# A decoder layer with MLA, cross attention and top-2 experts: softmax weights divided before their transposes, expert tiles from two tables with a scatter by token, no dense part

### What is the reference?

```
x = layernorm(x + mla(x))          # x: (16, 128, 256); 16 heads, latent of 64 for keys and values, 64 rope columns, causal
x = layernorm(x + xattn(x, ctx))   # 32 query heads, 8 groups of keys and values
x = layernorm(x + ffn(x))          # 8 experts of 256 columns, top 2

# mla, its end:
attn = softmax(where(causal, scores * scale, min))       # 16 sequences x 16 heads of 128 x 128
out = einsum('bhqk,bkhd->bqhd', attn, v).reshape(...) @ wo

# ffn:
top_vals, top_idx = top_k(x_flat @ w_router, 2)
probs = softmax(top_vals)
h = square(relu(einsum('nc,ecd->ned', x_flat, w_fc)))
y = einsum('ned,edc->nec', h, w_proj)
out = einsum('nec,ne->nc', y, w_tok)                     # w_tok holds probs at top_idx, 0 elsewhere
```

### Which lines change?

In the first attention the maximum is written negated and enters the exponential as its bias, per head, and the exponential accumulates the row sums (the scale has moved into the query's norm weights). GpSimd multiplies the weights with the reciprocals of the sums ahead of their transposes. The values product then keeps the 64 columns of values stationary and moves the transposed weights of two heads at a time, and its result is in the layout that the projection wants, so the transposes of the output and the division by VectorE are gone.

All 16 sequences are routed through tables: one of the first 12 sequences (31 tiles), one of the last 4 (15 tiles). The tables hold a number that names the token and which of its two choices it is; from it each tile gets the rows to gather and the rows of the output to scatter to. Each tile's product is scattered by an indirect DMA on GpSimd in place of a plain store, rows are read with plain DMAs, and the last scaling of a row is on ScalarE. The dense part is gone. The order of all calls is new on every engine.

```diff
-TC = 2
-PAIRS = TC // 2
-NA = B - TC
-NT = (TOPK * NA * S + E * (S - 1)) // S
+GROUPS = ((0, 12), (12, B))
+FIRST = [0]
+for lo, hi in GROUPS:
+    FIRST.append(FIRST[-1] + (TOPK * (hi - lo) * S + E * (S - 1)) // S)
+NT = FIRST[-1]
+NTG = max(b - a for a, b in zip(FIRST, FIRST[1:]))
 REG = B * S
-NG, NR = 4, 4
+NG, NY, NR, RB = 6, 4, 4, 2
...
-        ids_hbm = nc.dram_tensor("ids_hbm", (E * REG, 1), U32).ap()
-        y_hbm = nc.dram_tensor("y_hbm", (NT * S, D), F32).ap()
+        ids_hbm = nc.dram_tensor("ids_hbm", (2 * E * REG, 1), U32).ap()
+        y_hbm = nc.dram_tensor("y_hbm", (2 * REG + NT * S, D), F32).ap()
...
-            def load_table():
-                sp.wait_ge(d_id, 16 * 2 * NA)
-                sp.dma_start(idq, ids_hbm.rearrange("(q p) a -> q (p a)", p=128)).then_inc(d_tab, 16)
-
-            def tile_store(t):
-                sp.wait_ge(t_y, t + 1)
-                sp.dma_start(y_hbm[t * S:(t + 1) * S], ysb[t % 3]).then_inc(d_y[t % 3], 16)
...
+            def load_table(g):
+                sp.wait_ge(d_id[g], 16 * TOPK * (GROUPS[g][1] - GROUPS[g][0]))
+                if g > 0:
+                    sp.wait_ge(t_tab, 2 * g)
+                sp.dma_start(idq[:], ids_hbm[g * E * REG:(g + 1) * E * REG].rearrange("(q p) a -> q (p a)", p=128))\
+                  .then_inc(d_tab, 16)
...
+                if i - GROUPS[group_of(i)][0] < NR:
+                    for m in range(NY):
+                        sp.wait_ge(d_y[m], 16 * len(range(m, FIRST[group_of(i) + 1], NY)))
+                sp.dma_start(yrow[:, k], y_hbm[0:2 * REG].rearrange("(a i p) d -> i p a d", a=2, p=128)[i]).then_inc(c_x[k], 16)
...
-                    last = pe.matmul(ob[:, j * 65:(j + 1) * 65], PTa[:, n % 2, j * 128:(j + 1) * 128], kv[:],
+                for a in range(2):
+                    last = pe.matmul(ob[64 * a:64 * a + 64, 0:256], kv[:],
+                                     PTa[:, n % 2, :].rearrange("p (k a t) -> p a k t", k=2, a=2)[:, a],
                                      start=True, stop=True)
                 last.then_inc(p_pv, 1)
-
-            def mla_out_T(i, n):
-                have(pe, v_o, i, NCA, n + 1)
-                for k in range(2):
-                    last = pe.transpose(ob[:, k * 128:(k + 1) * 128],
-                                        Oa[:, 2 * k:2 * k + 2, :].rearrange("p h c -> p (h c)"), ident[:])
-                last.then_inc(p_oT, 1)
...
-            def hidden(b, e):
-                u = b * E + e
-                if u == 0:
-                    pe.wait_ge(wf_lo, WF_PARTS)
-                    pe.wait_ge(t_sq, NT)
-                if e == 0:
-                    pe.wait_ge(f_lo, (b + 1) * KT_D)
-                for m in range(2):
-                    if u > 0:
-                        pe.wait_ge(f_r, 2 * (u - 1) + m + 1)
-                    terms = []
-                    for k in range(KT_D):
-                        w, ts = slice(m * 128, (m + 1) * 128), slice(b * 256, (b + 1) * 256)
-                        terms += [(wfch[:, k, e, w], x2Th[:, k, ts]), (wfcl[:, k, e, w], x2Th[:, k, ts]),
-                                  (wfch[:, k, e, w], x2Tl[:, k, ts])]
-                    split_matmul(sa[m][:, 0:256], terms).then_inc(f_h, 1)
-
-            def project(b, e):
-                u = b * E + e
-                pe.wait_ge(f_sq, 2 * u + 2)
-                if u < 2:
-                    pe.wait_ge(t_y, NT)
+            def token_ids(g):
+                pe.wait_ge(t_tab, 2 * g + 2)
+                if g == 0:
+                    pe.wait_ge(a_pT, B * NCA)
                 else:
-                    pe.wait_ge(f_ac, 2 * (u - 1))
-                for t in range(2):
-                    ts = slice(t * 128, (t + 1) * 128)
-                    terms = []
-                    for k in range(KT_D):
-                        terms += [(h2h[:, u % 2, k, ts], wpjh[:, e, k, :]), (h2h[:, u % 2, k, ts], wpjl[:, e, k, :]),
-                                  (h2l[:, u % 2, k, ts], wpjh[:, e, k, :])]
-                    last = split_matmul((qb, ob)[u % 2][:, t * D:(t + 1) * D], terms)
-                last.then_inc(f_y, 1)
+                    pe.wait_ge(r_bs, B // BATCH)
+                n = FIRST[g + 1] - FIRST[g]
+                pe.matmul((sa[0], mb)[g][:, 0:n], idf[:], pick[:, 0:n], start=True, stop=True).then_inc(t_ids, 1)
...
+            route_logits(15)
+            route_count(15)
+            token_ids(0)
             tile_T(0)
...
-                have(act, g_sub, i, NCA, n + 1)
-                act.activation(Pa[:, n % 2, :], Pa[:, n % 2, :], ACT.Exp, scale=MLA_SCALE).then_inc(a_ex, 1)
+                have(act, v_mx, i, NCA, n + 1)
+                for j in range(HC):
+                    head = Pa[:, n % 2, j * 128:(j + 1) * 128]
+                    act.activation(head, head, ACT.Exp, bias=nmx[:, n % 2, j:j + 1],
+                                   accum_out=sums[:, n % 2, j:j + 1]).then_inc(a_ex, 1)
...
-                have(act, p_oT, i, NCA, n + 1)
+                have(act, p_pv, i, NCA, n + 1)
...
+            def row_norm(i):
+                k = i % NR
+                act.wait_ge(c_sh, i // RB + 1)
+                if i >= NR:
+                    act.wait_ge(c_out[k], 16 * (i // NR))
...
+                act.activation(orow[:, k, :], yrow[:, k, 0, :], ACT.Identity, bias=shc[:, k:k + 1], scale=rsc[:, k:k + 1]).then_inc(c_o, 1)
...
+                dve.tensor_reduce(nmx[:, n % 2, :], masked, AX.X, ALU.max, negate=True).then_inc(v_mx, 1)
+
+            def mla_sums_reciprocal(i, n):
+                have(dve, a_ex, i, NCA * HC, (n + 1) * HC)
+                dve.reciprocal(rec[:, n % 2, :], sums[:, n % 2, :]).then_inc(v_rc, 1)
...
-            def mla_out_norm(i, n):
-                have(dve, p_pv, i, NCA, n + 1)
-                if n > 0:
-                    have(dve, v_o, i, NCA, n)
-                else:
-                    freed(dve, v_o, i, NCA, NCA)
-                o = ob[:, 0:HC * 65].rearrange("p (h c) -> p h c", h=HC)
-                dve.reciprocal(rec[:].unsqueeze(2), o[:, :, KL:KL + 1]).then_inc(v_rc, 1)
-                have(dve, v_rc, i, NCA, n + 1)
-                dve.tensor_tensor(Oa[:], o[:, :, 0:KL], rec[:].unsqueeze(2).to_broadcast([128, HC, KL]), ALU.mult)\
-                   .then_inc(v_o, 1)
...
+            def token_ids_take(g):
+                dve.wait_ge(t_ids, g + 1)
+                lo, hi = FIRST[g], FIRST[g + 1]
+                n, c = hi - lo, 7 * g
+                z = (sa[0], mb)[g][:, 0:n]
+                pad, val, off, big, two = (slotv[:, k, 0:n] for k in range(5))
+                dve.tensor_scalar(pad, z, 0.0, padto[:], ALU.is_equal, ALU.mult).then_inc(t_w, 1)
+                dve.scalar_tensor_tensor(off, z, 0.0, rows128[:, lo:hi], ALU.is_equal, ALU.mult).then_inc(t_w, 1)
+                dve.wait_ge(t_w, c + 1)
+                dve.scalar_tensor_tensor(val, z, -1.0, pad, ALU.add, ALU.add).then_inc(t_w, 1)
+                dve.wait_ge(t_w, c + 3)
+                dve.tensor_scalar(big, val, float(REG), -float(REG), ALU.is_ge, ALU.mult).then_inc(t_w, 1)
+                dve.tensor_scalar(two, val, float(2 * REG), -float(REG), ALU.is_ge, ALU.mult).then_inc(t_w, 1)
+                dve.tensor_tensor(dst[:, lo:hi], val, off, ALU.add).then_inc(t_w, 1)
+                dve.wait_ge(t_w, c + 5)
+                dve.tensor_tensor(big, big, two, ALU.add).then_inc(t_w, 1)
+                dve.wait_ge(t_w, c + 7)
+                dve.tensor_tensor(src[:, lo:hi], val, big, ALU.add).then_inc(t_idu, 1)
...
-            def accumulate(b, e):
-                u = b * E + e
-                if e == 0:
-                    dve.wait_ge(f_ld[b], 16)
-                    dve.wait_ge(f_v, 11)
-                dve.wait_ge(f_y, u + 1)
-                for t in range(2):
-                    if e > 0:
-                        dve.wait_ge(f_ac, 2 * (u - 1) + t + 1)
-                    dve.scalar_tensor_tensor(acc[:, 2 * b + t, :], (qb, ob)[u % 2][:, t * D:(t + 1) * D],
-                                             wt[:, 2 * b + t, e:e + 1], (x2c if e == 0 else acc)[:, 2 * b + t, :],
-                                             ALU.mult, ALU.add).then_inc(f_ac, 1)
...
             def row_add(i):
-                dve.wait_ge(c_x[i % 2], 16 * (i // 2 + 1))
-                if i == 0:
-                    dve.wait_ge(f_v, 3)
-                dve.wait_ge(c_g[i % NR], 32 * (i // NR + 1))
-                dve.scalar_tensor_tensor(xrow[i % 2], g1[:, i % NR, :], pr[:, i, 0:1], xrow[i % 2], ALU.mult, ALU.add).then_inc(c_a, 1)
+                k = i % NR
+                dve.wait_ge(c_x[k], 32 * (i // NR + 1))
+                dve.wait_ge(f_v, 3 * group_of(i) + 3)
+                dve.scalar_tensor_tensor(xrow[:, k, :], yrow[:, k, 0, :], pr[:, i, 0:1], xrow[:, k, :], ALU.mult, ALU.add).then_inc(c_a, 1)
                 dve.wait_ge(c_a, 2 * i + 1)
```

(179 more changed lines are left out.)

1241 lines of the change are left out of this document (580 added, 661 removed).

### What does the profiler show before the change?

One profiled execution on the slowest core, in us unless ns is written; L12 is line 12 of the kernel. 1 busy time (PEld: TensorE's weight loads), 2 busy tenths in 40 slices (PEclk: granted clock), 3 DMA queues, 4 the chain that ended last, 5 costly groups with the idle time before them and its releaser, 6 DMA issues.

```text
span 842.0 us, 16684 instructions
## 1 busy us (share of the span) xinstructions
PE 710.8 (84%) x5500; PEld 608.5 (72%) x5500; DVE 606.0 (72%) x1454; ACT 410.9 (49%) x971; POOL 477.0 (57%) x652
## 2 busy tenths in 40 slices
PE   2768999999998998999899899989987779998500
PEld 2546788888886887888798788878865458888500
DVE  1425688888896887889798788969879744544754
ACT  0413347566563655556465555636457435665200
POOL 0014557667566666657666665757568544424684
PEclk9959999999998999999999999989998759999855
DMA  8420000000000100101000010000000023431243
GB/s 311 178 113 7 21 2 20 8 21 27 2 28 0 27 13 15 28 1 28 1 28 21 8 27 2 28 1 21 10 13 20 11 80 116 123 108 51 87 149 97
DMA packets 34708, 38.97 MB, mean 46 GB/s; under 512 B 7777, under 2 KB 31713, under 8 KB 33985
## 3 DMA queue, kind: packets, MB, share of 16 engines
q1 hardware_dynamic: 30704, 29.63, 10.7%
q0 software_dynamic: 3920, 8.28, 3.7%
HBM read 29.03 MB, written 8.86 MB: 45 GB/s over the span
## 4 chain that ended last, share of the span: by engine, by line
PE 57%; DVE 14%; POOL 10%; issue 10%; ACT 4%; DMA 3%; another core or an unknown queue 0%; SPq 0%; POOLq 0%; DVEq 0%; ACTq 0%
PE qb L668 6%; PE ob L668 6%; PE sa L708 5%; PE sa L668 5%; PE ob L729 5%; PE sx L798 5%; PE mb L668 3%; PE xo L808 3%; PE qb L697 3%; PE sa L715 3%; PE sx L788 3%; POOL Px L2535 3%; POOL ids_hbm L2476 2%; PE mb L776 2%; PE ob L736 2%
## 5 line engine op out<-in xcount | busy, mean ns | idle before, releaser
L2419 POOL TENSOR_TENSOR Px<-Px,mxx 128x512 f32<-128x512 f32 x128 | 133.4, 1044 | 58.0 <-DVE mxx L1868 57.2
L2413 POOL TENSOR_TENSOR Pa<-Pa,mxa 128x512 f32<-128x512 f32 x64 | 66.6, 1041 | 87.2 <-DVE mxa L1802 87.2
L1340 ACT ACTIVATE PTx<-sx 128x512 f32<-128x512 f32 x128 | 76.1, 594 | 62.1 <-PE sx L798 61.5
L1868 DVE TENSOR_REDUCE mxx<-Px 128x4 f32<-128x512 f32 x128 | 87.8, 686 | 4.4
L1865 DVE TENSOR_TENSOR Px<-sx,comb 128x512 f32<-128x512 f32 x128 | 87.6, 684 | 3.1 <-PE sx L788 2.2
L1332 ACT ACTIVATE Px<-Px 128x512 f32<-128x512 f32 x128 | 80.4, 628 | 9.7 <-POOL Px L2419 9.4
L798 PE MATMUL sx<-ident,Px 128*128 128x128 f32 x512 | 80.6, 281 | 3.1 <-ACT Px L1332 1.6
L1294 ACT ACTIVATE Pa<-Pa 128x512 f32<-128x512 f32 x64 | 40.4, 632 | 71.8 <-POOL Pa L2413 71.8
L708 PE MATMUL sa<-KT,QT 128*128 128x128 f32 x512 | 74.1, 291 | 0.8 <-DVE QT L1790 0.8
L708 PEld LDWEIGHTS sa<-KT,QT 128*128 128x128 f32 x512 | 69.0, 204 | 5.4 <-issue 3.1
L1790 DVE COPY QT<-qb 128x512 f32<-128x512 f32 x64 | 44.0, 687 | 36.0 <-PE qb L697 28.6
(11 more groups left out here) (270 smaller groups left out, 1940.0 us busy)
## 6 DMA issues: line engine op xcount, KB each, us to landing
stage<-in_wqnT SPq DMA_DIRECT2D x1, 2048.0 KB, 11.2
stage<-in_wo SPq DMA_DIRECT2D x1, 2048.0 KB, 13.2
xT<-in_xT SPq DMA_DIRECT2D x16, 128.0 KB, 3.1
stage<-in_wfc SPq DMA_DIRECT2D x1, 2048.0 KB, 7.4
stage<-in_wpj SPq DMA_DIRECT2D x1, 2048.0 KB, 12.0
ctxT<-in_ctxT SPq DMA_DIRECT2D x16, 128.0 KB, 2.5
x_res<-in_x SPq DMA_DIRECT2D x16, 128.0 KB, 3.1
x_hbm<-x SPq DMA_DIRECT2D x16, 128.0 KB, 2.9
```

The lines of the kernel that those rows point to most:

```text
L1340: act.activation(PTx[:, n % 2, :], sx[1][:], ACT.Copy).then_inc(b_pT, 1)
L1868: dve.tensor_reduce(mxx[:, n, :], masked, AX.X, ALU.max).then_inc(w_mx, 1)
L2413: gp.tensor_tensor(scores, scores, mxa[:].unsqueeze(2).to_broadcast([128, HC, 128]), ALU.subtract)\
L2419: gp.tensor_tensor(scores, scores, mxx[:, n, :].unsqueeze(2).to_broadcast([128, HC, 128]), ALU.subtract)\
```

### How long did it take before?

| what | value |
|---|---|
| median of 3 runs | 842.03 us (841.95 to 846.42) |
| the profiled execution's own time | 843.87 us |
| its span | 842.0 us |
| busy: TensorE, VectorE, GpSimd, ScalarE | 710.8, 606.0, 477.0, 410.9 us |
| TensorE busy, 150 to 250 us and 350 to 450 us | 99.38 and 96.74 of 100 us |
| VectorE, ScalarE, GpSimd busy, 350 to 450 us | 86.23, 57.20, 64.57 us |
| TensorE busy, 670 to 675 and 675 to 680 us | 2.77 and 2.76 of 5 us, granted clock 0.50 |
| TensorE busy, 700 to 720 us (expert tiles) | 19.24 of 20 us |
| TensorE, VectorE, GpSimd busy, 800 to 842 us | 0.00, 20.64, 27.50 us |

### Faster or slower?

The kernel now needs 3.0% less time.

The kernel after the change took 818.75 us (814.96 to 820.33) against 842.1 us before: a ratio of 0.9704, 95% interval 0.9656 to 0.9753, so 2.4% to 3.4% faster. The profiled execution took 817.27 us, its span is 815.4 us.

A forecast was written before the change was run, and what follows sets the result against it. TensorE's work was to set the pace of the steady stretch, GpSimd that of the expert tiles: 842 - 27 (attention) - 20 (expert part) + 4 (later first tile) = 799 us, range 776 to 822.

The forecast's parts named there:

- The new attention on TensorE: First attention: transposes go, 16 us; up to 0.4 us more a block if the two products overlap; 27 us taken in all.
- The gap ahead of the tiles: Before the first expert tile: starts some 4 us later, waiting for the last token block's route and longer VectorE steps.
- The expert part: Tiles and row work: GpSimd sets the pace at 2.5 us a tile; 20 us go from the 158 us before.
- The 116 us put down for 46 tiles: Expert tiles: a gather and a scatter per tile make 2.5 us on GpSimd, so 46 tiles take about 116 us.
- The end behind the last product: Behind the expert tiles: last scatter, loads, four rows and store, put at 22 us.

### Why the forecast's direction and range held while four of its terms missed

The main cause of the measured outcome is the pipelined stretch, in which the attention and the routers of all sequences run. From its first product to the last sequence's statistics (of its last normalisation, ahead of its router) it took 585.7 us in place of 642.7 us. Most of that is in the steady part: from the first sequence's output projection to the fifteenth's it took 456.7 us in place of 503.6 us, a step from one sequence to the next of 32.6 us in place of 36.0 us. That is 46.9 us gained over 14 steps. Of the 57 us gained in the whole stretch over half is given back, 12.7 us because the first product starts at 48.7 us and not at 36.0 us, and 20.9 us between the last sequence's statistics and the first expert tile. The expert tiles and the rows behind them took 3.1 us less. The kernel went from 842.1 to 818.75 us; the forecast was 799 us with a range of 776 to 822 us. It was kept in that range partly by luck. A gain of some 24 us that it did not name, from the scatters of token ids, made up for most of what it missed at the start, in the gap and in the expert part; without that gain, by an estimate that adds these 24 us, the kernel would have taken about 843 us, outside the range and no faster than before.

**The new attention on TensorE.** The forecast took 27 us for it: 16 us if the two values products of a block of four heads run one after the other, and up to 26 us more if they overlap, as they write different halves of the output partitions. The mechanism held. A values block occupies TensorE for 0.58 us, where products and transposes together took 1.03 to 1.05 us, so the two halves overlap for the most part: one after the other they would have taken the 0.92 us of four such instructions. In the trace the products of the two halves start 0.007 us apart, and those of the output projection, which has no such pair, 0.215 us apart. The Trainium skill, page TensorE: Matmul & The Clock Gate, section Part 3: Packing small matmuls, says that products which each fill only a part of the array can run concurrently at different tile positions, the column position following from where the output starts; the trace agrees, with 0.58 us in place of 0.92 us. The saving of 0.46 us a block is 1.8 us a step. With the products issued twice the block grew by 0.43 us, the step by 1.8 us to 34.4 us, and the kernel took 846.4 us, so TensorE's work does set this stretch's pace. ScalarE's busy share rose from 56% to 73% (281.96 of 500 us from 100 us on, and 359.01 of 490 us), as four exponentials of 0.40 us, each followed by a read of its sum of 0.198 us, stand in place of one of 0.63 us; it did not set the pace. Against the kernel before with only its id scatters spread, the steps of the change are 1.5 us shorter (478.0 - 456.7 = 21.3 us over 14 steps), and the stretch from the first product to the last statistics is 32.9 us shorter (618.6 against 585.7 us). The forecast's 27 us lie between the two. No run has the new attention alone, and the 32.9 us hold other parts of the new order too: 9.6 us of them are in the one step behind the fifteenth projection, 23.8 us in place of 33.4 us.

**The id scatters were left out of the forecast, and are some two fifths of what the pipelined stretch gained.** An id scatter writes the ids of a sequence's routed tokens into the table. The forecast's list of what the change moves named the attention, the tiles and the rows, but not that the four id scatters of a pair of sequences no longer stand in a row on GpSimd. In that row they held up the subtraction of the maxima for 5 us in every second step. With them spread, and nothing else of the change, the kernel before took 819.3 us, a ratio of 0.9681 (0.9621 to 0.9741), and its steps went from 36.0 to 34.1 us, 25.6 us over 14 steps; over the whole pipelined stretch it was 24.1 of the 57 us. Part of it is TensorE's clock: behind the stalls the granted clock was 0.50 (1.2 GHz) for 19.8 us in all, and 1.00 (2.4 GHz) from 100 to 600 us once they were gone. One reordering of instructions was worth as much as the whole change.

**The start was left out too.** It costs some 12 us, by the run that put it right. In the new order of the load queue the first sequence's x stands behind two loads of 2 MB each, and TensorE waits 12.77 us for it. With that load put first the first product started 12.3 us earlier and the kernel took 809.0 us in place of 818.75 us. A pipeline's prologue is part of its order, and the forecast read only its steps.

**The gap ahead of the tiles was forecast 4 us longer, and got 20.9 us longer.** The step named the right chain (route, table, ids) and took it too short, and missed what lies behind it: the first gather of tokens, issued 13 us after the last statistics, took 10.4 us to land where gathers before took 2.7 to 3.5 us. With 2.7 us for it the gap would be 18.7 us by an estimate (26.4 - 10.4 + 2.7), so about 13 of the 20.9 us are the chain and about 8 the gather. Four id scatters of sequences 12 and 13, and two of sequence 14, are issued 1.3 to 21 us ahead of that gather. In a kernel that issued it 1.7 us behind such a row of four, it took 24 us. With no id scatter near, it took 2.7 us, which shows that the id scatters are what delays it. The count from the row's first scatter to the gather's landing is about the same wherever the gather was issued: 29.7 us (633.0 to 662.7) and 28.8 us (629.8 to 658.6) in two kernels with four scatters ahead, 31.3 us (626.5 to 657.8) with two more behind them. The reading that fits is that the id scatters, which write single elements of 4 bytes, keep the queue or the memory busy long after their issue. It is no fixed price for each: six took hardly longer than four, and in the kernel before, the last four took 14.7 us from the first issue (653.07 us) to the landing (667.8 us), only half as long. Why the ones for the second table take longer stays open. The Trainium skill, page DMA: Bandwidth & Descriptors, section Specifications, says that transfers under 512 B are done by read-modify-write; the traces show the delay, and nothing in them shows that this is its cause.

**The expert part was forecast 20 us shorter and got 3.1 us shorter.** The forecast had GpSimd set the pace at 2.5 us a tile, with one gather and one scatter of 1.25 us each. It didn't: from the first tile to the 36th it took 85.2 us with the scatters on GpSimd and 83.5 us with plain stores on the sync engine, and between stalls a tile takes 2.1 to 2.4 us, TensorE's own pace. GpSimd works off its two DMAs a tile with a lag that six gather and four output buffers carry, and is late only at the end of the first table. The 116 us put down for 46 tiles were 126.5 us (660.75 us to the last product's end at 787.3 us), for other reasons: VectorE stood 5.6 us for the read of the second table at 701 us, and 8.7 us for the first row's load at 757.88 us, and as it works in order the tiles stood with it. Behind each of the two stalls the granted clock was 0.50 for a while (701 to 706 us, for one), and a tile took up to 3.1 and 3.25 us. The end behind the last product was 28.1 us, not 22 us.

**Moving the gap did not give it back.** With the first table ahead of the last router and the eight id scatters of the last four sequences one by one among the gathers, the gap was 5.5 us again and the kernel took 822 us: the last statistics came 7 us later, a product scatter then took 14.83 us to land, and the tiles stood for it. These eight id scatters fall in the time in which every tile needs two other DMAs of 128 KB. Of the eight, four did not exist in the kernel before, as the last two sequences went through the experts densely, and the other four were done when the first gather was issued. Two orders that moved them brought no gain, in one the gather and in the other a product scatter being late. A kernel without them was not tried, and how much of the change's time they are in all stays open.

### What carries over to other kernels?

Read a steady stretch step by step (a step being the work from one sequence's output projection to the next one's), not by its mean: steps that alternate between 34.5 and 38 to 42 us pointed here to work that came every second step, and spreading that work over the in-order queue took as much off this kernel as the whole rewrite. When a diff rewrites every engine's order, check its first and last steps as carefully as its body, first of all which load stands behind a large one. Small scatters to memory are to be counted as time on the DMA side (four of them took 14.7 us to land here), not only by the 1.3 us that their engine needs to issue each, and kept away from the gathers that a stage waits for.

### What did the runs show of the hardware that was not expected?

An id scatter is the indirect DMA that writes the ids of 128 routed tokens, 4 bytes each, into a table in memory. It keeps GpSimd busy for 1.0 us, and its own packets took 0.015 us each; the delay shows only on what comes behind. The packets of a token gather or a product scatter (4,096 bytes each) took a median of 0.16 to 0.18 us in every kernel. In the kernel before, which issues its gathers only after the id scatters have landed, none took over 1.0 us. In the kernel that had the id scatters singly among the gathers and product scatters they took up to 7.8 us, and in the one that issued the gathers right behind a row of four, up to 14 us. Scatters of whole rows did not do this: in the kernel after the change the product scatters and the row loads, of 1 KB rows, landed in 2.4 to 5.3 us, and the gathers of this kernel in 2.8 us in the median.

Two products of 128x256 that leave their results in different halves of the output partitions start 0.007 us apart in the trace, where the products of the output projection start 0.215 us apart.
